# Attention with experts on one core: query turning and gate product moved to the slot of the third key tile

## The chip, the cores and the metric

The kernel is one program on one NeuronCore of a Trainium2 chip. The metric is the device time of one execution in microseconds (us), the median of several runs.

The engines are TensorE (PE; its weight loads are shown apart as PEld), VectorE (DVE), ScalarE (ACT), GpSimd (POOL) and SyncE (SP, which issues most transfers). Each has a queue of its own and runs it in order; between engines the kernel orders work by semaphores that are written by hand.

## The reference

```python
x = x + attention(ctx, ctx, layernorm(x), mask)      # x: 4 x 256 x 128, ctx: 4 x 512 x 128
#   16 heads of 8; energy = q @ k.T, -1e20 where mask == 0; softmax(energy / sqrt(8)); @ v; @ W_out.T + b_out
x = x + moe(layernorm(x))
#   8 experts and a shared one, each silu(x @ w1.T) * (x @ w3.T) @ w2.T, inner size 256
#   softmax of x @ gate_w.T, plus a bias, picks the top 2 of 8 experts for each token; their scores weigh the outputs
```

## The kernel before

**Steps and slots.** Attention runs in 16 steps: step n is batch b = n // 4 and head group g = n % 4, with four heads. A step has four slots u = 0..3, one for each tile of 128 keys. The names below write a place as (g, u, "a" or "b").

**Two streams of scores.** Queries and keys are split into three bf16 parts that lie stacked in q_st and k_st, so that one bf16 product gives a score of float precision. A first stream (`max_scores`, PE L1116) makes scores with queries on partitions, seven tiles ahead of the second (LOOK = 7). DVE takes the masked maximum of each row from it (`row_max`, L819, one 128x512 instruction for each of two halves c = 0, 1). POOL splits the maximum in three parts into q_wide (`shift_parts`), PE turns these (op "shift", L1069) and ACT copies them into q_st, so that the second stream (`scores`, L1153, keys on partitions) comes out with the maximum subtracted. `masked` (L1167) adds the mask to it by products with a unit matrix, and ACT takes the exponential (L488). `values` (L1182) multiplies with v: in slot u = 0 the tiles 0 and 1 of step n-1, in slot u = 1 its tiles 2 and 3. `transpose_out` (L1191) turns the result at the head of slot u = 3, and DVE divides by the sum (`normalize`, behind its two maxima of slot 3).

**The ring of the first stream.** From tile 7 on `max_scores` has one PSUM bank for each half: half c of a tile may be written only when DVE has read half c of the tile before.

```python
r = CG * tile + c
ring = CG * (2 if tile < LOOK else 1)
if r >= ring:
    pe.wait_ge(max_taken, r - ring + 1)
```

**A slot on PE** is, in order: `transpose_out` if u = 3; max_scores of half 0, scores, max_scores of half 1, scores; `masked`; the side operations of place "a"; `values` if u is 0 or 1; those of place "b".

**Side operations.** Small jobs share one PSUM bank (MISC). `misc_all` is their order, and `misc_free` makes PE wait before each until the one before it has been read. They are: "turn" (L1061, eight transposes that bring half of a batch's queries from q_wide into the stack; ACT copies them with L418), "shift", "oT" (L1073), "wout" (L1079), "xT" (L1083) for the output of the batch before, "gate" (L1089, its product with the gate's weights; DVE copies it with L843) and "cwT". PE, ACT and DVE all walk through the same function `misc_ops`, which returns the operations of a place; so one entry in it sets where all three have them in their queues.

**What "turn" needs.** q_wide of batch b+1 is filled by POOL: `q_high` in the first step of batch b (g = 0), `q_low` in the second (g = 1), behind the `shift_parts` of that step. Its last instruction (L625) raises qp_ok, for which "turn" waits. The stack is read first seven tiles ahead of its batch, in slot (2, 1) of the batch before.

A PE instruction that waits holds back all that is behind it on PE.

Of the kernel before, what the change touches and what calls it, by code (L numbers as in the profile page):

```python
# [110 lines left out]
def build(nc, x, ctxT, ctx, mask, maskT, wo, bo, gateT, gbias, ffn, cst, idb, outT, comb):  # L111
    with ExitStack() as st:
# [147 lines left out]
        def misc_ops(n, u, place):  # L260
            b, g = divmod(n, GROUPS)
            at = (g, u, place)
            ops = []
            if (u, place) == (1 if n else 2, "b") and n + 1 < STEPS:
                ops.append(("shift", n + 1))
            if b + 1 < B:
                ops += {(1, 3, "b"): [("turn", 2 * b + 2)], (3, 3, "a"): [("turn", 2 * b + 3)]}.get(at, [])
            if b:
                ops += {(1, 0, "a"): [("oT", b - 1)], (1, 1, "a"): [("wout", b - 1)], (2, 0, "b"): [("xT", b - 1)],
                        (2, 3, "a"): [("gate", b - 1)]}.get(at, [])  # L270
            if (n, u, place) == CWT0:
                ops.append(("cwT", 0))
            return ops
# [11 lines left out]
        for n in range(STEPS):  # L285
            for u in range(KT):
                misc_all += misc_ops(n, u, "a") + misc_ops(n, u, "b")
# [106 lines left out]
        def _(act):  # L394
# [87 lines left out]
            for n in range(STEPS):  # L482
                for u in range(KT):
                    act.wait_ge(scored, KT * n + u + 1)
                    if n >= 2 and u == 0:
                        act.wait_ge(pv_ok, n - 1)
                    bank = 2 * (u % 2)
                    nc.scalar.activation(prob[n % 2][:, u].rearrange("p j q -> p (j q)"),  # L488
                                         ps[:, bank:bank + 2, :].rearrange("p a q -> p (a q)"),
                                         ACT.Exp, scale=SCALE).then_inc(exp_ok, 1)  # L490
                    for op in misc_ops(n, u, "a"):
                        misc_use(*op)
                    if u == max(VALUES_AT) and n:
                        pv_copy(n - 1)
                    for op in misc_ops(n, u, "b"):
                        misc_use(*op)
                    if (n, u) == ROUTE0:
                        route_exp(0)
                    if (n, u) in HIGH_AT:
                        w_high(HIGH_AT.index((n, u)))  # L500
# [877 lines left out]
```

## Time and profile before

| | before |
|---|---|
| median of 3 runs | 217.92 us (217.78 to 218.1) |
| profiled execution | 217.62 us |
| its span, first to last instruction | 215.8 us |
| mean granted clock of TensorE | 0.996 |
| busy: PE | 200.4 us (93%), 2166 instructions |
| busy: DVE | 164.1 us (76%) |
| busy: ACT | 144.9 us (67%) |
| busy: POOL | 131.7 us (61%) |

The profile is that of one execution. Its time is 1.8 us longer than its span, which lies outside the first and last instruction. Shares are averages over stages. The profile's clock in the text is in us from the start of the span. Matmuls are pipelined, so where one stage ends is best read from where the next one starts.

### The profile page before, as it was taken

The numbers are of one execution on the slowest core, as the hardware profiler recorded it, in microseconds if no ns is written. First come the engines' busy times: TensorE is split into PE (matmuls) and PEld (weight loads), VectorE is DVE, ScalarE is ACT, GpSimd is POOL, SyncE is SP. The second block draws the span as 40 slices with busy tenths as digits, with TensorE's granted clock in tenths as the row PEclk, the third lists the DMA queues.
The fourth block names the chain that finished last, engine by engine and source line by source line (L and its number), as shares of the span: only waits on it lengthen the run. The fifth ranks groups of instructions, "written<-read, shape, count | busy, mean of one in ns | idle before, by whom it ended". The sixth has DMA issues, their size and how long they took to land.

```text
span 215.8 us, 5605 instructions
## 1 busy us (share of the span) xinstructions
PE 200.4 (93%) x2166; PEld 126.3 (59%) x2166; DVE 164.1 (76%) x420; ACT 144.9 (67%) x181; POOL 131.7 (61%) x219
## 2 busy tenths in 40 slices
PE   1899899999999999999999999999989999999992
PEld 0564345454554544554544454788868888888871
DVE  4999988988798888987879901578986648667673
ACT  4772678888788797778886869469445445656541
POOL 6067996789797967936415800587804656567740
PEclk9999999999999999999999999999999999999998
DMA  6745993654008320040000003321004411422003
GB/s 195 224 99 95 284 332 127 173 98 173 3 28 235 93 90 3 0 125 6 0 3 3 0 6 103 121 49 49 2 6 147 166 53 28 142 83 66 0 0 97
DMA packets 14858, 18.91 MB, mean 88 GB/s; under 512 B 1456, under 2 KB 9456, under 8 KB 14832
## 3 DMA queue, kind: packets, MB, share of 16 engines
q1 hardware_dynamic: 14224, 18.17, 28.9%
q10 hardware_dynamic: 608, 0.39, 0.7%
q8 instruction: 17, 0.28, 0.6%
q14 instruction: 9, 0.07, 0.1%
HBM read 14.59 MB, written 0.56 MB: 70 GB/s over the span
## 4 chain that ended last, share of the span: by engine, by line
PE 68%; DVE 21%; issue 4%; ACT 3%; DMA 2%; POOL 0%; DVEq 0%; ACTq 0%
PE ps L1197 28%; PE ps L1182 15%; DVE junk L819 13%; PE ps L1116 8%; PE ps L1167 4%; PE ps L1153 4%; PE ps L1069 2%; DMA vN<-in_ctx 2%; PE ps L1061 2%; DVE g_p L983 1%; PE ps L1079 1%; DVE prob L978 1%; DVE k_st L983 1%; PE ps L1089 1%; PE ps L1073 1%
## 5 line engine op out<-in xcount | busy, mean ns | idle before, releaser
L819 DVE CUSTOM_DVE_ANT_0 junk<-ps,mask_b 128x512 bf16<-128x512 f32 x128 | 82.5, 687 | 12.2 <-PE ps L1116 11.8
L488 ACT ACTIVATE prob<-ps 128x1024 f32<-128x1024 f32 x64 | 65.5, 1026 | 21.8 <-PE ps L1167 21.7
L751 POOL TENSOR_TENSOR prob<-prob 128x512 f32<-128x512 f32 x32 | 44.6, 1412 | 38.2 <-ACT prob L506 28.5
L1116 PE MATMUL ps<-k_st,q_st 51*64 51x512 bf16 x256 | 42.9, 391 | 5.5 <-DVE rmax L819 0.8
L1197 PE MATMUL ps<-xn_p,w_p 128*128 128x512 f32 x168 | 42.8, 398 | 0.0
L1153 PE MATMUL ps<-q_st,k_st 51*64 51x256 bf16 x512 | 41.9, 278 | 0.0
L1197 PEld LDWEIGHTS ps<-xn_p,w_p 128*128 128x128 f32 x168 | 30.8, 188 | 6.9 <-issue 0.4
L1182 PE MATMUL ps<-prob,v_st 128*32 128x256 f32 x512 | 34.1, 385 | 0.2 <-ACT prob L488 0.2
L1116 PEld LDWEIGHTS ps<-k_st,q_st 51*64 51x64 bf16 x256 | 13.8, 104 | 25.7 <-issue 11.5
L506 ACT ACTIVATE prob<-ps 128x1024 f32<-128x1024 f32 x17 | 17.5, 1029 | 16.6 <-PE ps L1197 14.7
L1167 PE MATMUL ps<-mask_t,identb 64*64 64x512 bf16 x128 | 24.7, 377 | 0.0
L1167 PE MATMUL ps<-mask_s,identb 64*64 64x512 bf16 x128 | 24.7, 378 | 0.0
L1182 PEld LDWEIGHTS ps<-prob,v_st 128*32 128x32 f32 x512 | 13.5, 109 | 14.6 <-ACT prob L488 5.9
L655 POOL CAST q_wide<-rmax 128x8 bf16<-128x8 f32 x16 | 6.1, 380 | 20.3 <-DVE rmax L819 20.3
L1153 PEld LDWEIGHTS ps<-q_st,k_st 51*64 51x64 bf16 x512 | 16.3, 105 | 1.7 <-issue 1.3
L978 DVE TENSOR_TENSOR ps<-prob,ps 128x1024 f32<-128x1024 f32 x11 | 13.5, 1227 | 2.9 <-POOL prob L751 2.5
L1222 PE MATMUL ps<-identb 128*128 128x256 bf16 x48 | 8.8, 322 | 4.7 <-DMA identb<-in_idb 4.7
L1167 PEld LDWEIGHTS ps<-mask_s,identb 64*64 64x64 bf16 x128 | 12.6, 106 | 0.0
L1167 PEld LDWEIGHTS ps<-mask_t,identb 64*64 64x64 bf16 x128 | 12.4, 106 | 0.0
L1197 PE MATMUL ps<-xn_p,k_st 128*128 128x512 f32 x48 | 12.1, 395 | 0.0
L1197 PE MATMUL ps<-k_st,w_p 128*128 128x512 f32 x42 | 11.1, 400 | 0.8 <-DVE k_st L983 0.8
L983 DVE TENSOR_TENSOR k_st<-ps,k_st 128x1024 fp32r<-128x1024 f32 x5 | 6.1, 1224 | 7.0 <-ACT k_st L513 7.0
(139 smaller groups left out, 334.5 us busy)
## 6 DMA issues: line engine op xcount, KB each, us to landing
prob<-comb_dram SPq DMA_DIRECT2D x16, 256.0 KB, 3.2
w_raw<-in_ffn SPq DMA_DIRECT2D x9, 384.0 KB, 3.5
k_st<-k_part SPq DMA_DIRECT2D x36, 64.0 KB
mask_i<-in_mask SPq DMA_DIRECT2D x4, 512.0 KB, 5.0
mask_ti<-in_maskT SPq DMA_DIRECT2D x4, 512.0 KB, 5.6
mask_s<-mask_t SPq DMA_DIRECT2D x8, 128.0 KB, 2.9
vN<-in_ctx SPq DMA_DIRECT2D x1, 768.0 KB, 8.7
kT<-in_ctxT SPq DMA_DIRECT2D x1, 512.0 KB, 8.8
```

Source lines behind the costliest of these rows:

```text
L488: nc.scalar.activation(prob[n % 2][:, u].rearrange("p j q -> p (j q)"), ps[:, bank:bank + 2, :].rearrange("p a q -> p (a q)"), ACT.Exp, sc ...
L506: nc.scalar.activation(sil[v % 2], ps[:, H1(v):H1(v) + MT, :].rearrange("p m t -> p (m t)"), ACT.Silu).then_inc(sil_ok, 1)
L751: G.tensor_tensor(own, own, cb[k % 3], ALU.mult).then_inc(scaled_ok, 1)
L819: V.tensor_tensor_reduce(out=junk[:, c, :], in0=ps[:, max_bank(n, w, c), :], in1=mask_b[:, QT * b + t, :], scale=1.0, scalar=LOWEST, op0=A ...
L978: V.tensor_tensor(product(v), sil[v % 2], ps[:, bank:bank + MT, :].rearrange("p m t -> p (m t)"), ALU.mult).then_inc(gat_ok, 1)
L983: V.tensor_tensor(g_p[v % 2][1].rearrange("p m t -> p (m t)"), product(v), g_p[v % 2][0].bitcast(F32).rearrange("p m t -> p (m t)"), ALU.s ...
L1116: ins = T.matmul(ps[half:half + RG, max_bank(n, w, c), :], rows(q_st, b, c)[:, 2 * g + i, P * t + half:P * t + half + RG], rows(k_st, b, c ...
L1153: T.matmul(ps[half:half + RG, 2 * (u % 2) + c, SQ * i:SQ * (i + 1)], rows(k_st, b, c)[:, 2 * g + i, P * u + half:P * u + half + RG], rows( ...
L1167: ins = T.matmul(ps[half:half + RG, 2 * (u % 2) + c, :].rearrange("p (i q) -> p i q", i=2), identb[RG * c:RG * (c + 1), 0, RG * c:RG * (c ...
L1182: ins = T.matmul(ps[32 * j:32 * j + 32, PVB, 0:SQ], v_st[:, n % GROUPS, u, j, :], prob[n % 2][:, u, j, :], start=(u == 0), stop=(u == KT - 1),
L1197: ins = T.matmul(ps[:, bank, :], lhs[a], rhs[b], start=start and k == 0, stop=stop and k == 2, skip_group_check=True)
L1222: T.matmul(ps[:, PVB, 0:2 * P], identb[:, 0, :], identb[:].rearrange("p a b -> p (a b)"), start=True, stop=True)
```

## The change

Three entries of `misc_ops` move. "turn" for the first half of the next batch's queries goes from the end of slot 3 of the second step (1, 3, "b") to the end of slot 2 (1, 2, "b"); "turn" for the second half from (3, 3, "a") to (3, 2, "b"); "gate" from (2, 3, "a") to (2, 2, "b"). No instruction is added or removed. Slot 2 has no `values`, so that the moved operation stands behind the masks of the third key tile and directly ahead of `transpose_out`, which opens slot 3. The change touches nine places: "turn" in steps 1, 3, 5, 7, 9 and 11, "gate" in steps 6, 10 and 14.

```diff
             if b + 1 < B:
-                ops += {(1, 3, "b"): [("turn", 2 * b + 2)], (3, 3, "a"): [("turn", 2 * b + 3)]}.get(at, [])
+                ops += {(1, 2, "b"): [("turn", 2 * b + 2)], (3, 2, "b"): [("turn", 2 * b + 3)]}.get(at, [])
             if b:
                 ops += {(1, 0, "a"): [("oT", b - 1)], (1, 1, "a"): [("wout", b - 1)], (2, 0, "b"): [("xT", b - 1)],
-                        (2, 3, "a"): [("gate", b - 1)]}.get(at, [])
+                        (2, 2, "b"): [("gate", b - 1)]}.get(at, [])
```

On PE, in step 1, these rows follow the masks of slot 2. L1191 is `transpose_out`, L1061 is "turn"; of the L1116 and L1153 rows the first four are slot 3, and the last row opens slot 0 of the next step. Before:

```order
L1191 MATMUL ps<-cs,pv_sb 128x128 x2
L1116 MATMUL ps<-k_st,q_st 64x512 x2
L1153 MATMUL ps<-q_st,k_st 64x256 x4
L1116 MATMUL ps<-k_st,q_st 64x512 x2
L1153 MATMUL ps<-q_st,k_st 64x256 x4
L1167 MATMUL ps<-mask_t,identb 64x512
L1167 MATMUL ps<-mask_s,identb 64x512 x2
L1167 MATMUL ps<-mask_t,identb 64x512
L1061 MATMUL ps<-identb,q_wide 128x128 x8
L1116 MATMUL ps<-k_st,q_st 64x512 x2
```

And of the change, from the same masks on:

```order
L1061 MATMUL ps<-identb,q_wide 128x128 x8
L1191 MATMUL ps<-cs,pv_sb 128x128 x2
L1116 MATMUL ps<-k_st,q_st 64x512 x2
L1153 MATMUL ps<-q_st,k_st 64x256 x4
L1116 MATMUL ps<-k_st,q_st 64x512 x2
L1153 MATMUL ps<-q_st,k_st 64x256 x4
L1167 MATMUL ps<-mask_t,identb 64x512
L1167 MATMUL ps<-mask_s,identb 64x512 x2
L1167 MATMUL ps<-mask_t,identb 64x512
L1116 MATMUL ps<-k_st,q_st 64x512 x2
```

"turn" has moved from behind all of slot 3 to ahead of it; slot 3 and the transposes stand behind it, and slot 0 follows slot 3 at once. The same holds for the other "turn" places and, with L1089 in place of L1061, for "gate".

On ACT the copy that reads "turn" (L418) moves ahead of one exponential (L488). At its first place in the queue:

```order
 L432 COPY pv_sb<-ps 128x256
 L425 COPY q_st<-ps 128x512
-L488 ACTIVATE prob<-ps 128x1024 x2
+L488 ACTIVATE prob<-ps 128x1024
 L418 COPY q_st<-ps 128x1024
-L488 ACTIVATE prob<-ps 128x1024 x2
+L488 ACTIVATE prob<-ps 128x1024 x3
```

The exponential of slot 3 now comes behind the copy. DVE's copy of the gate product (L843) moves likewise ahead of the two maxima of slot 3. The queues of POOL and SP are the same in both kernels.

## Rows read from the trace of the kernel before

**Rows 1.** The page: busy time of engines, and the chain that ended last.

```profile
PE 200.4 (93%) x2166; PEld 126.3 (59%) x2166; DVE 164.1 (76%) x420; ACT 144.9 (67%) x181; POOL 131.7 (61%) x219
PE 68%; DVE 21%; issue 4%; ACT 3%; DMA 2%; POOL 0%; DVEq 0%; ACTq 0%
```

**Rows 2.** Attention: length, busy PE, PEld, DVE, ACT, POOL, granted clock, DMA share, GB/s.

```profile
20.00:124.00 104.00, 99.25 (x1563) 50.98 (x1561) 90.88 (x305) 82.83 (x108) 75.49 (x164) 1.00 0.34 94
```

**Rows 3.** PE in order of time, step 9: start, duration, line, count.

```profile
87.62 0.44 PE L1191 MATMUL ps<-cs,pv_sb 128*128 128x128 f32 x2
88.13 0.40 PE L1116 MATMUL ps<-k_st,q_st 51*64 51x512 bf16 x2
...
89.21 0.62 PE L1061 MATMUL ps<-identb,q_wide 128*128 128x128 bf16 x8
89.76 0.40 PE L1116 MATMUL ps<-k_st,q_st 51*64 51x512 bf16 x2
...
90.01 0.38 PE L1116 MATMUL ps<-k_st,q_st 51*64 51x512 bf16 x2
...
90.54 0.42 PE L1182 MATMUL ps<-prob,v_st 128*32 128x256 f32 x4
```

**Rows 4.** The chain in order of time: start, duration, what; "gate" and `transpose_out`.

```profile
96.46 0.54 PE ps L1089 x4
...
122.96 0.37 PE ps L1191 x2
```

**Rows 5.** DVE in order of time, step 9: maxima of slots 2 and 3.

```profile
87.90 0.08 DVE L819 DVE_READ_ACCUMULATOR2_ANT rmax<- 128x1 f32 x1
...
88.57 0.69 DVE L819 CUSTOM_DVE_ANT_0 junk<-ps,mask_b 128x512 bf16<-128x512 f32 x1
89.19 0.08 DVE L819 DVE_READ_ACCUMULATOR2_ANT rmax<- 128x1 f32 x1
```

**Rows 6.** PE in step 12, which has no side operation behind slot 3.

```profile
108.91 0.40 PE L1116 MATMUL ps<-k_st,q_st 51*64 51x512 bf16 x2
...
111.28 0.44 PE L1073 MATMUL ps<-cs,o_nat 128*128 128x128 f32 x2
```

**Rows 7.** PE in step 10, `transpose_out`, slot 3's first product, and `values`.

```profile
94.79 0.44 PE L1191 MATMUL ps<-cs,pv_sb 128*128 128x128 f32 x2
95.31 0.40 PE L1116 MATMUL ps<-k_st,q_st 51*64 51x512 bf16 x2
...
97.71 0.42 PE L1182 MATMUL ps<-prob,v_st 128*32 128x256 f32 x4
```

**Rows 8.** POOL and PE in step 1: last part of q_wide, `transpose_out`, slot 3.

```profile
31.06 0.73 POOL L625 TENSOR_TENSOR q_wide<-q_rest,q_wide 128x256 bf16<-128x256 f32 x1
...
30.89 0.44 PE L1191 MATMUL ps<-cs,pv_sb 128*128 128x128 f32 x2
31.41 0.40 PE L1116 MATMUL ps<-k_st,q_st 51*64 51x512 bf16 x2
```

**Rows 9.** A wait of PE for POOL at the start; in brackets idle time and releaser.

```profile
17.25 0.23 POOL L661 TENSOR_TENSOR q_wide<-s_rest,q_wide 128x8 bf16<-128x8 f32 x1
...
17.63 0.38 PE L1069 MATMUL ps<-identb,q_wide 128*128 128x128 bf16 x4 [0.32 <-POOL q_wide L661]
```

**Rows 10.** ACT and PE's weight load where PE waits for ACT.

```profile
133.29 0.35 ACT L432 COPY pv_sb<-ps 128x256 f32<-128x256 f32 x1
...
133.70 0.20 PEld L1191 LDWEIGHTS ps<-cs,pv_sb 128*128 128x128 f32 x2 [0.32 <-ACT pv_sb L432]
```

**Rows 11.** ACT and POOL in step 9: copy of the shift, last part of q_wide.

```profile
86.58 0.73 POOL L625 TENSOR_TENSOR q_wide<-q_rest,q_wide 128x256 bf16<-128x256 f32 x1
...
86.95 0.59 ACT L425 COPY q_st<-ps 128x512 bf16<-128x512 bf16 x1
```

**Rows 12.** ACT and PE in step 14: copy of the shift, `transpose_out`.

```profile
122.43 0.58 ACT L425 COPY q_st<-ps 128x512 bf16<-128x512 bf16 x1
...
122.89 0.44 PE L1191 MATMUL ps<-cs,pv_sb 128*128 128x128 f32 x2
```

## The prediction

> **What bounds the kernel now.** I read the page first. PE is busy for 93% of the span, and the chain that ended last runs on PE for 68% and on DVE for 21% [rows 1]. So PE is the first engine to look at, but in a fifth of the time something on DVE ends last, and the change acts in just the stage where the two alternate. The table by stretches says that PE's clock is granted in full over all attention steps, and that PE lacks 4.75 us of being busy in 104 [rows 2]. Then I followed one step in order of time. The reader is to see three things in it.
>
> First, slots 0 and 1 hold `values`, about 1 us of PE work, and there PE is the bound. Slots 2 and 3 have none, and there DVE's maxima are the bound, through the ring of one bank a half. In step 9 the masks of slot 2 end at 87.62, where `transpose_out` starts [rows 3]. The transposes take 0.37 [rows 4], so PE is free for slot 3 at 87.99. Its first product starts at 88.13 [rows 3], since DVE has read half 0 of the tile before only at 87.90 + 0.08 = 87.98 [rows 5]. The slack in front of slot 3 is thus 88.13 - 87.99 = 0.14 us, and not the length of a side operation.
>
> Second, DVE's maximum for half 0 of slot 3 starts at 88.57, which is 0.44 behind PE's product, and that for half 1 at 89.19, 0.62 later [rows 5]. DVE had no work to spare there: when the product comes later, both maxima do, and with them the bank that slot 0 of the next step needs.
>
> Third, the side operation behind slot 3 stands in a gap that exists anyway. With "turn" in it, from slot 3's first product to the start of `values` is 90.54 - 88.13 = 2.41 us [rows 3]. In step 12, which has nothing there, from slot 3's first product to the next work behind slot 0's masks is 111.28 - 108.91 = 2.37 us [rows 6]. So 0.55 us of "turn" (89.76 - 89.21 [rows 3]) cost 0.04 us where they stand: PE would wait for DVE instead. The chain of waits names PE at L1061 for them, but it is a near tie.
>
> **The change part by part.** Nothing is added or removed. Nine operations leave the gap behind slot 3, which gives back 0.04 us each, and go ahead of `transpose_out`, where 0.14 us of slack is. Slot 0's half 1 then comes out with DVE as its releaser, and slots 0 and 1 are PE's, so what slot 3 loses is passed on to the end. The cost of a moved operation is how much later slot 3's first product starts, less 0.04.
>
> *"turn" in steps 3, 5, 7, 9, 11.* Step 9 stands for all: 87.62 + 0.55 + 0.37 = 88.54 against 88.13, so 0.41 late; 0.41 - 0.04 = 0.37 us. Five of them: 1.85 us.
>
> *"gate" in steps 6 and 10.* It takes 0.54 [rows 4]. In step 10: 94.79 + 0.54 + 0.37 = 95.70 against 95.31 [rows 7], 0.39 late. The stretch behind it is the same as with "turn", 97.71 - 94.79 = 2.92 [rows 7] against 90.54 - 87.62 = 2.92 [rows 3], so again 0.04 off: 0.35 us. Two: 0.70 us. DVE's copy of the product falls into the time in which DVE now waits for slot 3, and costs nothing; without that cover it would be below 0.2 us.
>
> *"turn" in step 1.* Here a wait comes on top. The operation needs q_wide of batch 1, whose last part POOL starts at 31.06 and ends at 31.79, but the masks of slot 2 end at 30.89 [rows 8]. At its old place it was late enough. Now PE stands, and all behind it stands: `transpose_out`, the exponentials' scores of slot 3, and DVE's next maxima. From a POOL instruction's end to a PE product that waits for it is 17.63 - 17.48 = 0.15 us [rows 9]. So "turn" starts at 31.94, slot 3 at 31.94 + 0.55 + 0.37 = 32.86 instead of 31.41 [rows 8]: 1.45 late, less 0.04 is 1.41 us. If POOL's release reached PE at once, it would be 1.26.
>
> *"gate" in step 14.* The maxima are all made by then, so no ring binds and PE's order is a mere swap. But the bank it uses must be free: ACT copies the shift until 123.01, and the masks end at 122.89 [rows 12]. From an ACT copy's end to PE's load behind it is 133.70 - 133.64 = 0.06 us [rows 10]. The gate starts at 123.07, 0.18 us late. In the other steps the same two conditions are met in time: in step 9 the shift is copied at 87.54, and q_wide is ready at 87.31 [rows 11], against 87.62; with 0.06 and 0.15 added that is 87.60 and 87.46. It is close, so I take 0 there, with up to 0.1 a place as the other end.
>
> *ACT.* The copy of "turn" now comes before the exponential of slot 3 and delays that one. PE asks for that exponential only in slot 1 of the next step, behind a slot 0 with `values`; hidden. Once that cover were gone, it would cost what the copy delays it, a few tenths.
>
> The Trainium skill says on the page "TensorE: Matmul & The Clock Gate" (Part 2, step by step) that PE may pull weight loads ahead of matmuls in flight, but that matmuls stay in program order. By this rule only a weight load could slip past the waiting "turn" of step 1, and what stands behind it could not fill the wait, which speaks against this place; the sum would stay as it is. If PE could run the ready transposes during the wait, step 1 would cost 0.37 less, and the sum would be 3.8.
>
> **Sum.** 1.85 + 0.70 + 1.41 + 0.18 = 4.14 us. The profiled execution took 217.62, so 221.76. That execution lies 0.3 below the median of the runs shown (217.92), within their spread; I forecast 221.8 us, 1.8% slower.
>
> **The rivals.**
>
> *A. Only the new waits count (a gain is missed, not much lost).* If the 0.4 us by which slot 3 starts late were taken back by DVE or in slot 0, only step 1 and step 14 cost: 1.6 us, 219.2. For it: DVE has idle time in slots 0 and 1. Against it: the ring has one bank a half, and slot 0's half 1 needs the late maximum.
>
> *B. Faster.* The mechanism: PE is the bound all through, so that 0.54 us of work taken out behind slot 3 is a full gain, while in front of slot 3 at least the slack of 0.14 swallows part of it. Then each of eight places gains 0.14 us, 1.1 in all; and if slot 3 itself made up for the lateness too, each gains up to 0.54, 4.3 in all. The waits of 1.6 are to be paid from that, so it decides from 0.2 us a place on (1.6 / 8), which is the slack and 0.06 more. Midway, at 0.34 a place, it gives 217.62 + 1.6 - 2.7 = 216.5; at its end 214.9. For it are the 93% and the chain's naming of L1061. Against it is the comparison of 2.41 with 2.37.
>
> *C. No change.* Gains of B cancel the waits: within 0.4 us of 217.9.
>
> *D. More waits.* If the close conditions of steps 3 to 11 fail by 0.1 us a place, or later slots lose a product's turn in the ring as well, 0.7 to 1.5 us are added: 222.5 to 223.3.
>
> *E. The clock.* PE gets more short idle pieces in slots 2 and 3. If its clock fell to the lower level, 1.2 GHz, in one whole step (from `values` to `values` 97.71 - 90.54 = 7.2 us [rows 3, 7], of which PE works some 6.8 by the share of busy time [rows 2]), that work would take twice as long: 228.6. In the trace the clock is in full at 1.00 over 104 us with such pieces in every step [rows 2]. The Trainium skill describes on the page "TensorE: Matmul & The Clock Gate" (A second HAM failure mode) that frequent short idle pieces between groups of matmuls, made by cycling through PSUM, let the clock swing between its two levels; this trace shows such a ring and no swing.
>
> **How the numbers follow.** Forecast 0.72, A 0.08, B 0.05, C 0.03, D 0.11, E 0.01. The forecast's own bounds: low with 0.3 us instead of 0.37 at seven places and 1.26 in step 1, 217.62 + 3.5 = 221.1; high by the median and 0.1 at a few places, 222.3. The range reaches a little toward A on the one side and into D on the other: 220.6 to 222.8. A measurement of this kernel can tell about 0.2%, 0.4 us, from no change. Faster by more than that 0.05, within it 0.03, slower 0.92.
>
> **What would show it.** In the trace of the changed kernel: in step 1, PE idle ahead of L1061 with POOL's L625 as releaser, and L1061 about 1.05 us behind the masks of slot 2. In steps 3 to 11, L1191 0.55 later than before from those masks, slot 3's first product 0.92 behind them instead of 0.51, DVE idle in front of its maximum of slot 3 by about 0.4 where it had nearly none, and then PE idle ahead of both products of slot 0. The stretch from slot 2's masks to `values` grows from 2.92 to about 3.29. The stage behind attention keeps its length. The forecast is wrong if that stretch stays at 2.92, if POOL finishes q_wide of batch 1 earlier, or if a later stage turns out to wait for something other than PE's progress.

## Result and the profile after

| | before | after |
|---|---|---|
| median | 218.01 us (217.78 to 218.12, 4 runs) | 220.89 us (220.66 to 220.96, 4 runs) |
| ratio after to before | | 1.0131, 95% interval 1.0113 to 1.0149 |
| profiled execution, its span | 217.62 us, 215.8 us | 220.66 us, 218.9 us |

The change makes the kernel 2.88 us slower. The forecast was 221.8 us in a range of 220.6 to 222.8: the sign and the places hold, and one term, used at eight places, was too large. The sum had 4.14 us more than before. The profiled executions differ by 220.66 - 217.62 = 3.04. The same lines of the page as in [rows 1], and of the table by stretches as in [rows 2], now for 107 us:

```profile
PE 199.3 (91%) x2166; PEld 125.5 (57%) x2166; DVE 163.6 (75%) x420; ACT 145.5 (66%) x181; POOL 131.6 (60%) x219
PE 65%; DVE 18%; POOL 5%; issue 4%; ACT 4%; DMA 2%; POOLq 0%; DVEq 0%; ACTq 0%
```

```profile
20.00:127.00 107.00, 98.46 (x1561) 50.60 (x1563) 90.48 (x305) 83.44 (x107) 75.47 (x164) 1.00 0.32 92
```

PE's work is the same 2166 instructions, but PE now lacks 8.54 us of being busy in 107, where it lacked 4.75 in 104. The clock is granted in full, 1.00. POOL has come into the chain that ended last.

To place the loss I measure the stage from the first `values` product (27.01 before, 27.03 after) to the first one of step 15 (126.43 and 129.54): 99.42 and 102.51 us, 3.09 more. The span grew by 3.1, so all of it lies in this stage.

Step 9 after, PE and one weight load (PEld) in order of time, to be laid beside [rows 3]. The masks of slot 2 end where "turn" starts. (On the rows of `values` the count is only of what lay in the window that was viewed.)

```profile
89.82 0.62 PE L1061 MATMUL ps<-identb,q_wide 128*128 128x128 bf16 x8
90.22 0.20 PEld L1191 LDWEIGHTS ps<-cs,pv_sb 128*128 128x128 f32 x2
90.28 0.39 PE L1191 MATMUL ps<-cs,pv_sb 128*128 128x128 f32 x2
90.60 0.40 PE L1116 MATMUL ps<-k_st,q_st 51*64 51x512 bf16 x2
...
91.89 0.40 PE L1116 MATMUL ps<-k_st,q_st 51*64 51x512 bf16 x2 [0.41 <-DVE rmax L819]
...
92.41 0.40 PE L1116 MATMUL ps<-k_st,q_st 51*64 51x512 bf16 x2
...
92.97 0.42 PE L1182 MATMUL ps<-prob,v_st 128*32 128x256 f32 x4
```

Three readings. From the masks of slot 2 to slot 3's first product are 90.60 - 89.82 = 0.78 us, where it was 0.51 before and 0.92 was forecast. From there to `values` are 2.37 us, just what step 12 had with nothing behind slot 3 [rows 6]. And slot 0's first product has DVE as its releaser: where "turn" stood, PE is idle. Slot 0's second product is 92.41 - 91.89 = 0.52 behind the first, where it was 0.25 before, so PE waits there too. The whole stretch is 3.15 instead of 2.92, so the step lost 0.23.

The weight load of `transpose_out` starts at 90.22 and its product at 90.28, 0.06 later. Before, behind the masks, the load started with its product, which is at 87.62 [rows 3]:

```profile
87.61 0.20 PEld L1191 LDWEIGHTS ps<-cs,pv_sb 128*128 128x128 f32 x2 [0.31 <-issue]
```

The size of the gaps can be worked out from step 12 before, whose slot 3 starts at 108.91 [rows 6]. The two products of its slot 0 are:

```profile
110.20 0.40 PE L1116 MATMUL ps<-k_st,q_st 51*64 51x512 bf16 x2
...
110.72 0.40 PE L1116 MATMUL ps<-k_st,q_st 51*64 51x512 bf16 x2
```

From slot to slot DVE's pace gives 110.20 - 108.91 = 1.29 us. PE needs 90.54 - 89.76 = 0.78 for a slot in which it waits for nothing [rows 3]. The difference is 0.51 us: what PE can do beside a slot before it falls behind DVE. Behind slot 3 this is not one idle piece: part of it lies ahead of slot 0's first product and part between its two products, which are 0.52 apart here and 0.25 apart in [rows 3].

DVE in the same step 9 after, beside [rows 5]; in brackets its idle time:

```profile
90.11 0.68 DVE L819 CUSTOM_DVE_ANT_0 junk<-ps,mask_b 128x512 bf16<-128x512 f32 x1
...
91.04 0.69 DVE L819 CUSTOM_DVE_ANT_0 junk<-ps,mask_b 128x512 bf16<-128x512 f32 x1 [0.24 <-PE ps L1116]
91.66 0.08 DVE L819 DVE_READ_ACCUMULATOR2_ANT rmax<- 128x1 f32 x1
```

DVE's first maximum of slot 3 is 0.44 behind PE's product, as before, and DVE now stands idle for 0.24 us ahead of it, where about 0.4 was forecast. It ends at 91.74, and slot 0's first product starts at 91.89, 0.15 later. Before, slot 3's first product at 88.13 was just as far behind the end of DVE's maximum at 87.98 [rows 5]: that fits DVE as the releaser there too, though the profile names none.

Step 1, beside [rows 8], POOL's last part of q_wide and PE:

```profile
31.07 0.73 POOL L625 TENSOR_TENSOR q_wide<-q_rest,q_wide 128x256 bf16<-128x256 f32 x1
...
31.95 0.61 PE L1061 MATMUL ps<-identb,q_wide 128*128 128x128 bf16 x8 [0.96 <-POOL q_wide L625]
...
32.39 0.39 PE L1191 MATMUL ps<-cs,pv_sb 128*128 128x128 f32 x2
...
32.70 0.40 PE L1116 MATMUL ps<-k_st,q_st 51*64 51x512 bf16 x2
...
35.08 1.07 PE L1182 MATMUL ps<-prob,v_st 128*32 128x256 f32 x16
```

The wait is there: PE stands 0.96 us for POOL. `values` starts at 35.08 instead of 33.82; taking off the 0.02 by which this run began later, step 1 lost 1.24 us.

"gate" in step 10, beside [rows 7], and in step 14 ACT's copy and the gate behind it, beside [rows 12]:

```profile
97.22 0.61 PE L1089 MATMUL ps<-gate_sb,xn 128*128 128x8 f32 x4
97.69 0.42 PE L1191 MATMUL ps<-cs,pv_sb 128*128 128x128 f32 x2
98.04 0.40 PE L1116 MATMUL ps<-k_st,q_st 51*64 51x512 bf16 x2
```

```profile
125.36 0.58 ACT L425 COPY q_st<-ps 128x512 bf16<-128x512 bf16 x1
...
126.00 0.61 PE L1089 MATMUL ps<-gate_sb,xn 128*128 128x8 f32 x4
```

The gate and the transposes take 0.47 and 0.35 us, from the start of one group to the start of the next. In step 14 the gate starts 0.06 after the copy's end at 125.94, which is the wait that was forecast.

### The profile page after: what moved, and what is told of

Read it like the earlier page. It is cut to its first block, busy times and chain, and to the rows that moved or that the text cites. A ratio compares the mean times of both kernels' runs of the same rounds, so it can differ in the third digit from the quotient of the medians.

```text
span 218.9 us, 5605 instructions
## 1 busy us (share of the span) xinstructions
PE 199.3 (91%) x2166; PEld 125.5 (57%) x2166; DVE 163.6 (75%) x420; ACT 145.5 (66%) x181; POOL 131.6 (60%) x219
## 4 chain that ended last, share of the span: by engine, by line
PE 65%; DVE 18%; POOL 5%; issue 4%; ACT 4%; DMA 2%; POOLq 0%; DVEq 0%; ACTq 0%
PE ps L1197 28%; PE ps L1182 14%; DVE junk L819 11%; PE ps L1116 7%; PE ps L1167 4%; PE ps L1153 4%; PE ps L1069 2%; PE ps L1061 2%; DMA vN<-in_ctx 2%; DVE g_p L983 1%; PE ps L1191 1%; PE ps L1079 1%; DVE prob L978 1%; DVE k_st L983 1%; POOL xhat L586 1%
## 5 line engine op out<-in xcount | busy, mean ns | idle before, releaser
L488 ACT ACTIVATE prob<-ps 128x1024 f32<-128x1024 f32 x64 | 65.5, 1026 | 22.9 <-PE ps L1167 22.9
L1116 PE MATMUL ps<-k_st,q_st 51*64 51x512 bf16 x256 | 43.0, 392 | 8.2 <-DVE rmax L819 4.2
L1153 PE MATMUL ps<-q_st,k_st 51*64 51x256 bf16 x512 | 42.2, 278 | 0.0
L1116 PEld LDWEIGHTS ps<-k_st,q_st 51*64 51x64 bf16 x256 | 13.8, 104 | 30.6 <-issue 17.2
L1153 PEld LDWEIGHTS ps<-q_st,k_st 51*64 51x64 bf16 x512 | 15.9, 105 | 1.7 <-issue 1.3
```

Source lines behind the costliest of these rows:

```text
L1116: ins = T.matmul(ps[half:half + RG, max_bank(n, w, c), :], rows(q_st, b, c)[:, 2 * g + i, P * t + half:P * t + half + RG], rows(k_st, b, c ...
L1153: T.matmul(ps[half:half + RG, 2 * (u % 2) + c, SQ * i:SQ * (i + 1)], rows(k_st, b, c)[:, 2 * g + i, P * u + half:P * u + half + RG], rows( ...
```

## The experiments

In the table "stage" is the length from the first `values` to that of step 15, read from each trace, less the 99.42 us of before.

| kernel | median | ratio to before, 95% interval | stage |
|---|---|---|---|
| the change | 220.89 | 1.0131 (1.0113 to 1.0149) | +3.09 |
| first-half turn alone | 219.50 | 1.0076 (1.0061 to 1.0091) | +1.72 |
| second-half turn alone | 218.26 | 1.0012 (0.9996 to 1.0028) | +0.68 |
| gate alone | 218.65 | 1.0044 (1.0027 to 1.0062) | +0.73 |
| the change, step 1 as before | 219.59 | 1.0088 (1.0064 to 1.0111) | +1.86 |
| the change, transposes behind slot 3 | 218.99 | 1.0059 (1.0042 to 1.0076) | +1.20 |
| before, shift moved in 5 steps | 216.20 | 0.9931 (0.9916 to 0.9946) | -1.42 |
| before, shift moved in 13 steps | 214.24 | 0.9846 (0.9831 to 0.9860) | -3.44 |
| before, shift moved in 5, transposes behind | 216.10 | 0.9932 (0.9917 to 0.9946) | -1.61 |

Before had a median of 217.85 us (15 runs) beside the first four experiments and 217.68 (7 runs) beside the last four.

**First-half turn alone.**

```diff
-                ops += {(1, 3, "b"): [("turn", 2 * b + 2)], (3, 3, "a"): [("turn", 2 * b + 3)]}.get(at, [])
+                ops += {(1, 2, "b"): [("turn", 2 * b + 2)], (3, 3, "a"): [("turn", 2 * b + 3)]}.get(at, [])
```

> Only the turn of the first half moves (steps 1, 5, 9). Place theory (each moved operation costs what it makes slot 3's first product later, plus the wait for POOL in step 1): 1.24 + 2 x 0.23 = 1.70 us over before, 219.7, with PE idle ahead of L1061 in step 1. Rival (the cost is spread evenly over the nine moved operations, 2.9 / 9 each): 1.0 us, 219.0.

Measured: 1.72 us in the stage and 1.65 by the medians, as the place theory had it; the rival's 1.0 us (a ratio of 1.0046) is outside the interval. The wait stands at the same place:

```profile
31.88 0.61 PE L1061 MATMUL ps<-identb,q_wide 128*128 128x128 bf16 x8 [1.00 <-POOL q_wide L625]
```

**Second-half turn alone.**

```diff
+                ops += {(1, 3, "b"): [("turn", 2 * b + 2)], (3, 2, "b"): [("turn", 2 * b + 3)]}.get(at, [])
```

> Only the turn of the second half moves (steps 3, 7, 11), which waits for nothing. Place theory: 3 x 0.23 = 0.7 us, 218.7. Rival (only waits cost, the operations without one are free): within 0.2 us of before.

Measured: the median is 0.41 us above before. The interval of the ratio (0.9996 to 1.0028) is -0.1 to +0.6 us: it holds no change, and the 0.7 that I expected lies just outside, so the times don't bear out the expectation. The profiled execution is 0.58 above that of before (218.20 and 217.62). Its stage is 0.68 us longer, and steps 3, 7 and 11 take 7.03, 7.04 and 7.03 us from `values` to `values` against 6.80 or 6.81 before. So operations without a wait cost too, though here this is seen in one execution only.

**Gate alone.**

```diff
-                        (2, 3, "a"): [("gate", b - 1)]}.get(at, [])
+                        (2, 2, "b"): [("gate", b - 1)]}.get(at, [])
```

> Only the gate product moves (steps 6, 10, 14). Place theory: 2 x 0.265 in steps 6 and 10 and 0.18 in step 14 for the wait for ACT's copy, 0.7 us in all, 218.7. Rival (only waits cost): 0.2 us, 218.2.

Measured: 0.73 us in the stage: 0.26 and 0.27 in steps 6 and 10, 0.18 in step 14, and the rest is rounding. The median is 0.8 above before. Its profiled execution began some 1.0 us later (first `values` at 27.98): its granted clock was 0.89 over the first 16 us, where it was 1.00 before. That lies ahead of the places that were moved; the stage leaves it out.

The three parts add up to 1.72 + 0.68 + 0.73 = 3.13 us against 3.09 together: they don't influence one another.

**The change, step 1 as before.**

```diff
-                ops += {(1, 2, "b"): [("turn", 2 * b + 2)], (3, 2, "b"): [("turn", 2 * b + 3)]}.get(at, [])
+                ops += {(1, 2 if b else 3, "b"): [("turn", 2 * b + 2)], (3, 2, "b"): [("turn", 2 * b + 3)]}.get(at, [])
```

> The change, but the turn of step 1 stays at its old place. If the wait for POOL in step 1 is worth 1.24 us in the end, 220.9 - 1.2 = 219.6, or 1.65 over before. Rival (a later stage takes the wait back, since POOL and DVE then lag less): 220.5 or more.

Measured: 219.59 us and +1.86 in the stage, 1.23 less than the change. No later stage takes the wait back.

**The change, transposes behind slot 3.** In steps 1 to 13 `transpose_out` moves from the head of slot 3 to its end.

```diff
-                    if u == TURN_AT and n:
+                    if u == TURN_AT and n and not (n < STEPS - 2):
                         transpose_out(n - 1)
...
                     for op in misc_ops(n, u, "b"):
                         misc_op(*op)
+                    if u == TURN_AT and n and (n < STEPS - 2):
+                        transpose_out(n - 1)
```

> The change, and in steps 1 to 13 the output transposes go from the head of slot 3 to behind its masks, so that the two groups swap places. Gap theory (in front of slot 3 and behind it PE would wait for DVE for about 0.51 us each time, and only what exceeds a gap costs): the turn alone takes 0.55 against 0.51, the transposes 0.37 against 0.51, so seven places cost 0 to 0.04 each; with 1.05 in step 1 and 0.18 in step 14 the kernel takes 1.2 to 1.5 us more than before, 219.4. Rival (an operation a slot earlier costs in itself, by its copy ahead of the exponential or by what it delays on DVE): as the change, 220.9.

Measured: 218.99 us, and +1.20 in the stage, which is 1.02 in step 1 and 0.18 in step 14. All seven other places cost nothing, within 0.01 us each: the turn or gate stands as early as in the change, its copy is as early on ACT or DVE, and the loss is gone. (This profiled execution, too, had a clock of 0.89 over its first 16 us and reached `values` at 27.95, which is why its rows lie later.) PE in step 9:

```profile
89.58 0.62 PE L1061 MATMUL ps<-identb,q_wide 128*128 128x128 bf16 x8
90.14 0.40 PE L1116 MATMUL ps<-k_st,q_st 51*64 51x512 bf16 x2
...
91.18 0.44 PE L1191 MATMUL ps<-cs,pv_sb 128*128 128x128 f32 x2
91.55 0.40 PE L1116 MATMUL ps<-k_st,q_st 51*64 51x512 bf16 x2
...
92.51 0.42 PE L1182 MATMUL ps<-prob,v_st 128*32 128x256 f32 x4
```

The stretch is 92.51 - 89.58 = 2.93 us, that of before. The turn by itself takes 0.56 again (0.46 beside the transposes), and the transposes by themselves 0.37 (0.32 beside the turn).

**Before, shift moved in five steps.** If a gap of 0.51 us stands in front of slot 3 and `transpose_out` fills 0.37 of it, something can be moved in from slot 1, where PE is the bound. The "shift" (L1069) goes from the end of slot 1 to the end of slot 2 in the steps with nothing behind slot 3.

```diff
-            if (u, place) == (1 if n else 2, "b") and n + 1 < STEPS:
+            if (u, place) == (2 if n in (0, 2, 4, 8, 12, 13) else 1, "b") and n + 1 < STEPS:
```

> The kernel before, but the shift (0.33 us on PE) leaves the end of slot 1, where PE is the bound, for the end of slot 2 in steps 2, 4, 8, 12, 13. Gap theory: next to the transposes the two take 0.33 + 0.37 - 0.14 = 0.56 against the gap of 0.51, so each step wins 0.28: 1.4 us faster, 216.6. Rival (PE is the bound in all slots, order is no matter): within 0.2 us of before.

Measured: 216.20 us, ratio 0.9931, 1.42 us off the stage. So the order matters, and PE is not the bound in slots 2 and 3. PE in step 2:

```profile
37.31 0.40 PE L1069 MATMUL ps<-identb,q_wide 128*128 128x128 bf16 x4
37.55 0.39 PE L1191 MATMUL ps<-cs,pv_sb 128*128 128x128 f32 x2
37.87 0.40 PE L1116 MATMUL ps<-k_st,q_st 51*64 51x512 bf16 x2
...
40.24 0.64 PE L1182 MATMUL ps<-prob,v_st 128*32 128x256 f32 x8
```

Shift and transposes take 0.24 + 0.32 = 0.56, 0.05 over the gap, and again 40.24 - 37.87 = 2.37 follow.

**Before, shift moved in all thirteen steps.**

```diff
+            if (u, place) == (2 if n < 14 else 1, "b") and n + 1 < STEPS:
```

> The kernel before, but the shift goes to the end of slot 2 in steps 1 to 13. In the eight steps that have a turn or a gate behind slot 3 this one must wait for ACT's copy of the shift, which now comes behind the exponential of slot 2: about 0.07 us late and 0.07 beyond the gap, so 0.2 is won instead of 0.28. Gap theory: 1.4 + 8 x 0.2 = 3.0 us faster, 215.0. Rival (the wait for the copy eats the gain in these eight): as the run with five steps, 216.6. PE-bound rival: no change.

Measured: 214.24 us, ratio 0.9846, faster than both kernels. Steps with an operation behind slot 3 win 0.25 each and not 0.2. ACT and PE in step 9:

```profile
86.22 0.58 ACT L425 COPY q_st<-ps 128x512 bf16<-128x512 bf16 x1
...
85.17 0.40 PE L1069 MATMUL ps<-identb,q_wide 128*128 128x128 bf16 x4
...
85.73 0.40 PE L1116 MATMUL ps<-k_st,q_st 51*64 51x512 bf16 x2
...
86.85 0.62 PE L1061 MATMUL ps<-identb,q_wide 128*128 128x128 bf16 x8
...
88.17 0.42 PE L1182 MATMUL ps<-prob,v_st 128*32 128x256 f32 x4
```

The turn waits for the copy of the shift: that ends at 86.80 and the turn starts at 86.85, 0.38 behind the start of slot 3's masks where 0.32 is usual, so PE waits for about 0.06. The stretch is 88.17 - 85.17 = 3.00 us, 0.08 over that of before: 0.05 in front of slot 3 (0.56 instead of 0.51) and 0.03 behind it (2.44 instead of 2.41), so half of the wait is hidden. For these 0.08, 0.33 are taken out of slot 1.

**Before, shift moved in five steps, transposes behind slot 3 there.**

```diff
+                    if u == TURN_AT and n and (n in (2, 4, 8, 12, 13)):
+                        transpose_out(n - 1)
```

> As the run with the shift moved in five steps, but there the transposes go behind slot 3's masks, so that each gap holds one group: 0.33 and 0.37 against 0.51 each. Gap theory: each of the five steps wins the whole 0.33, 1.65 us in all, 216.3, or 0.25 less than the run with the transposes left at the head. Rival (a group of products costs the same wherever it stands behind masks): the same as that run.

Measured: -1.61 us in the stage, 0.19 less than with the transposes at the head, where 0.25 was expected; but the medians (216.10 and 216.20) and intervals can't tell the two apart. In the trace each gap holds one group, and step 2 takes its whole gain:

```profile
37.48 0.40 PE L1069 MATMUL ps<-identb,q_wide 128*128 128x128 bf16 x4
37.99 0.40 PE L1116 MATMUL ps<-k_st,q_st 51*64 51x512 bf16 x2
...
39.07 0.44 PE L1191 MATMUL ps<-cs,pv_sb 128*128 128x128 f32 x2
...
40.36 0.42 PE L1182 MATMUL ps<-prob,v_st 128*32 128x256 f32 x4
```

It is 2.88 us from shift to `values`, where the transposes at the head gave 40.24 - 37.31 = 2.93. Slot 3's first product comes 37.99 - 37.48 = 0.51 behind the masks, just as it did before with the longer transposes in front of it: neither group sets its time there.

## Why the prediction came out as it did

- **The gap behind slot 3 pays 0.04, not 0.55.** Right: 2.37 us follow slot 3's first product in the changed steps. Moving the operation away freed no more than the 0.04.
- **Slack of 0.14 in front of slot 3, then DVE late.** Right: the swap of turn and transposes removed the whole loss at seven places, which leaves the occupation of this gap as the cause, and neither the early copy on ACT nor its early place in DVE's queue.
- **The wait for POOL in step 1.** The start was forecast at 31.94 and came at 31.95. The price of the step was 1.24 instead of 1.41, by the term below; it isn't given back later.
- **The wait of 0.18 in step 14.** Right.
- **The step that was mis-sized: "87.62 + 0.55 + 0.37 = 88.54".** I added the lengths that the two groups have when each stands between products of scores. Side by side they take 0.78 in steps 3 to 11 and not 0.92; gate and transposes 0.82 and not 0.91; in step 1 turn and transposes 32.70 - 31.95 = 0.75. With these the sum is 4.14 - 5 x 0.14 - 2 x 0.09 - 0.17 = 3.09, which is the stage's growth. I had treated the order of the groups as free for their own lengths.
- **The range held by its margin.** The measured 220.89 lies below the forecast's own lower bound of 221.1, which came from 0.3 us a place and a quick release by POOL in step 1. Neither is what happened: the places cost 0.22 to 0.27, and POOL's release took 0.15 as assumed. The value is in the range because the range was stretched toward rival A, and A did not come. The mechanism held; that the number fell inside is in part luck.
- **Weight loads that start early.** I wrote that early weight loads would leave the sum as it is. After the change the load of L1191 starts 0.06 ahead of its product, while the turn is still at work; before, the two started together (87.61 and 87.62). The Trainium skill says on the page "TensorE: Matmul & The Clock Gate" (Part 2, step by step) that weight loads are pulled ahead of matmuls in flight; the load at 90.22 agrees with it. I had looked at this only for the waiting turn of step 1, and not at places where two groups of full-array products touch. The 0.06 are about what the transposes are shorter by (0.37 to 0.32), but the turn itself is 0.09 shorter, and no run shows why. The cause of the 0.14 stays open; the runs show only that the saving comes with the neighbourhood.
- **The rivals.** A (only waits cost) falls by the swap experiment and by the steps of the second-half turn. B (PE the bound everywhere) falls by the moved shift, which changed no work and won 3.44 us. C (no change) falls by the interval, 1.0113 and more. D did not come: in step 9 the shift's copy by ACT ended at 89.73, 0.09 ahead of the turn, and only 0.06 were needed. E did not come: the clock stayed at 1.00.

## What to carry to other kernels

An engine that is busy for 93% can still have gaps that belong to another engine's ring. Measure each gap (here 0.51 us in front of slot 3 and behind it, DVE's 1.29 less PE's 0.78) and what already lies in it, before an operation is put there: only the excess costs, and what leaves a gap gains next to nothing. The gain is in moving work from slots where the engine is the bound into gaps with room, as the shift did. And an operation moved earlier must be checked in its first iteration, when its producer has had the least time.

## What the runs showed of the hardware beyond that

The length of a group of PE instructions, from its start to the start of the next group, depends on its neighbours. Eight bf16 transposes of the full array take 0.55 to 0.56 us when products on 64x64 quarters follow, and 0.46 when float transposes of the full array follow; two float transposes take 0.37 alone and 0.32 behind them; four bf16 transposes take 0.33 and 0.24; the gate's four float products 0.54 and 0.47. From the end of a POOL instruction to the PE product that waits for it were 0.15 us, twice (17.48 to 17.63 before, 31.80 to 31.95 after), and from the end of DVE's maximum 0.15 us as well (87.98 to 88.13 before, 91.74 to 91.89 after).
